# A mixture-of-experts kernel whose first pair takes three shared chunks ahead of its routed quarters

**Profiler page.** How to read it: one execution, slowest core, us unless ns; L and a number is a source line. 1 busy time by engine, 2 the same in 40 slices (tenths; PEclk the granted TensorE clock), 3 DMA queues, 4 the chain that set the end, 5 groups by cost and what they waited for, 6 DMA issues and landing times.

```text
span 433.0 us, 8037 instructions
## 1 busy us (share of the span) xinstructions
PE 422.3 (98%) x3054; PEld 395.0 (91%) x3054; DVE 282.7 (65%) x369; ACT 230.1 (53%) x302; POOL 4.9 (1%) x9
## 2 busy tenths in 40 slices
PE   6899999999999999999999999999999999999995
PEld 4899999999999999999999999999999999999995
DVE  6898684876667476576567847477656656665552
ACT  5686574555556445464545645346554544555431
POOL 3100000000000000000000000000000000000000
PEclk9999999999999999999999999999999999999999
DMA  4774442283444344124545323424334444332001
GB/s 156 309 254 164 180 182 88 97 324 117 156 137 152 127 145 147 66 81 148 195 145 173 103 99 110 145 81 145 136 100 149 167 146 147 95 124 74 2 0 50
DMA packets 14077, 58.62 MB, mean 135 GB/s; under 512 B 1377, under 2 KB 3681, under 8 KB 14049
## 3 DMA queue, kind: packets, MB, share of 16 engines
q1 hardware_dynamic: 14048, 58.24, 38.7%
HBM read 56.14 MB, written 2.10 MB: 134 GB/s over the span
## 4 chain that ended last, share of the span: by engine, by line
PE 96%; DVE 1%; DMA 1%; ACT 0%; issue 0%; SPq 0%
PE out_ps L528 10%; PE out_ps L527 10%; PE gate_ps L526 10%; PE out_ps L526 10%; PE gate_ps L527 10%; PE gate_ps L528 10%; PE up_ps L527 10%; PE up_ps L526 10%; PE up_ps L528 10%; PE l_ps L526 1%; PE l_ps L527 1%; PE l_ps L528 1%; DMA x_in<-x 1%; DVE x L420 0%; DVE prob L366 0%
## 5 line engine op out<-in xcount | busy, mean ns | idle before, releaser
L387 DVE TENSOR_TENSOR w_lo<-w_raw,w_hi 128x1536 fp32r<-128x1536 f32 x64 | 112.2, 1753 | 4.8 <-ACT w_hi L289 4.7
L296 ACT ACTIVATE gelu<-gate_ps 128x512 f32<-128x512 f32 x96 | 57.2, 596 | 102.0 <-PE gate_ps L528 102.0
L289 ACT ACTIVATE w_hi<-w_raw 128x1536 fp32r<-128x1536 f32 x64 | 94.7, 1480 | 0.1
L459 DVE SCALAR_TENSOR_TENSOR hid<-gelu,route_w,up_ps 128x512 f32<-128x512 f32 x64 | 47.8, 746 | 71.3 <-PE up_ps L528 45.3
L308 ACT ACTIVATE hid_hi<-hid 128x512 fp32r<-128x512 f32 x96 | 60.6, 631 | 61.4 <-DVE hid L456 43.2
L387 DVE TENSOR_TENSOR hid_lo<-hid,hid_hi 128x512 fp32r<-128x512 f32 x96 | 66.0, 687 | 19.0 <-ACT hid_hi L308 19.0
L528 PE MATMUL out_ps<-hid_hi,w_hi 128*128 128x256 f32 x256 | 72.2, 282 | 0.0
L527 PE MATMUL out_ps<-hid_lo,w_hi 128*128 128x256 f32 x256 | 72.0, 281 | 0.0
L526 PE MATMUL out_ps<-hid_hi,w_lo 128*128 128x256 f32 x256 | 72.0, 281 | 0.0
L526 PE MATMUL gate_ps<-x_hi,w_lo 128*128 128x256 f32 (+1 forms) x256 | 71.4, 279 | 0.1
L527 PE MATMUL gate_ps<-x_lo,w_hi 128*128 128x256 f32 (+1 forms) x256 | 71.1, 278 | 0.0
(11 more groups left out here) (78 smaller groups left out, 616.4 us busy)
## 6 DMA issues: line engine op xcount, KB each, us to landing
w_raw<-experts SPq DMA_DIRECT2D x64, 768.0 KB, 4.4
s_raw<-shared SPq DMA_DIRECT2D x8, 384.0 KB, 3.2
x_in<-x SPq DMA_DIRECT2D x4, 512.0 KB, 4.8
outT<-y SPq DMA_DIRECT2D x8, 256.0 KB, 2.9
small_in<-small SPq DMA_DIRECT2D x1, 293.0 KB, 2.8
base<-base_wT SPq DMA_DIRECT2D x1, 256.0 KB, 4.3
```

The source lines that it names most:

```text
L289: nc.scalar.activation(w_hi[:, r % SPLIT, :], w_raw[:, r % RAW, :], ACT.Copy).then_inc(w_hi_done, 1)
L296: nc.scalar.activation(gelu[:, s % 2, :], gate_ps[s % 2][:], ACT.Gelu_apprx_tanh) \
L387: return nc.vector.tensor_tensor(out, value, hi.bitcast(F32), ALU.subtract)
L459: ins = nc.vector.scalar_tensor_tensor(hid[:, s % 2, :], gelu[:, s % 2, :], w, up_ps[s % 2][:], ALU.mult, ALU.mult)
```

**Starting point.**

| | before |
|---|---|
| timed executions, median (lowest to highest), us | 435.33 (435.17 to 435.81) |
| profiled execution, span from first to last instruction, us | 433.0 |
| PE busy, us (share of the span) | 422.3 (98%) |
| DVE busy, us | 282.7 (65%) |
| ACT busy, us | 230.1 (53%) |
| PE's share of the chain that ended last | 96% |
| mean granted TensorE clock, share of full speed | 0.998 |

**Task.**

```python
def layer0(x, w, W_base, b_base, As, Bs):            # x: 8 items x 256 tokens x 256 features
    out = jnp.einsum('btc,oc->bto', x, W_base) + b_base
    h = jnp.einsum('btc,erc->bter', x, As)
    lora = jnp.einsum('bter,eor,be->bto', h, Bs, w)
    return out + lora * 2.0

def gemma_mlp(x, gate_w, up_w, down_w):               # 256 -> 1024 -> 256
    return (gelu(x @ gate_w) * (x @ up_w)) @ down_w

def layer1(x, router_logits, ...):
    rw = jax.nn.softmax(router_logits, axis=-1)
    w, sel = jax.lax.top_k(rw, 2)
    w = w / w.sum(axis=-1, keepdims=True)             # and a mix with weight 1/12, equal in value
    out = sum over the two picked experts e of an item: w[e] * gemma_mlp(x, gate[e], up[e], down[e])
    return out + gemma_mlp(x, shared_gate, shared_up, shared_down)

x = x + layer0(x, cond_8, W_base, b_base, As, Bs)
x = x + layer1(x, cond_8, ...)                        # cond_8 (8 x 8) is also the router's logits
```

**Modification.** The first pair has an order of its own: S0 S1 S2, then R0 to R5, then S3 and on as before. Chunks 0 to 2 are loaded at once at the start, chunk 0 into its own buffer and chunks 1 and 2 into the fourth slot of the experts' landing buffer, each with a semaphore of its own; the fourth quarter's load waits until they are split. Quarters 0 and 1 and chunks 1 and 2 are split inside the first steps. On VectorE, W0 comes ahead of the softmax and the two picks, both x1 come behind these, and the other six picks and the weights behind x1. The first x is loaded in two transfers, one for each item. The later pairs keep their order. The new semaphores' declarations are left out below.

```diff
@@ -54,10 +54,13 @@
     AHEAD = 2
     TOP = 8
     WARM = 18
+    LEAD = 3
     X_STEP, LORA_STEP, W_STEP, L0_STEP, X1_STEP = 3, 6, 8, 11, 13
 
-    def step_of(r):
-
+    def step_of(r, first=False):
+
+        if first and r < LEAD * PER_S:
+            return LEAD + r
         return (PER_S + 1) * (r // PER_S) + 1 + r % PER_S
 
     def earlier(it):
@@ -67,6 +70,24 @@
     KINDS = []
     for j in range(CHUNKS):
         KINDS += [(True, j)] + [(False, j * PER_S + i) for i in range(PER_S)]
+
+    MIXED = LEAD + LEAD * PER_S
+    FIRST_KINDS = [(True, j) for j in range(LEAD)] + [(False, r) for r in range(LEAD * PER_S)] + KINDS[MIXED:]
+    assert len(FIRST_KINDS) == STEPS and KINDS[MIXED] == (True, LEAD) and LEAD * CW <= CW + QW
+
+    def kinds_of(it):
+        return FIRST_KINDS if isinstance(it, int) and it == 0 else KINDS
+
+    def parts_made_at(s):
+
+        is_shared, n = FIRST_KINDS[s]
+        if s == 0:
+            return [(True, 1), (True, 2)]
+        if s < LEAD:
+            return [(False, s - 1)]
+        if is_shared:
+            return [(True, n + 1)] if n + 1 < CHUNKS else []
+        return [(False, n + AHEAD)] + ([(True, LEAD)] if n == LEAD else [])
 
     ctx = ExitStack()
     with ctx:
@@ -174,6 +197,10 @@
         def cols(start, n):
             return slice(start, start + n) if isinstance(start, int) else bass.ds(start, n)
 
+        def s_landing(j):
+
+            return w_raw[:, RAW - 1, (j - 1) * CW:j * CW] if 1 <= j < LEAD else s_raw[:]
+
         block = ctx.enter_context(nc.Block())
 
 
@@ -182,16 +209,16 @@
             numbers = top_e[:].rearrange("p b n -> p (b n)")
 
             def load_x(it):
-                if earlier(it):
-
-                    sp.wait_ge(x1_done, it * ITEMS)
+                sp.wait_ge(x1_done, it * ITEMS)
                 sp.dma_start(x_in[:].rearrange("p (n t) -> p n t", t=T),
                              x_v[:, cols(it * (ITEMS * KH), ITEMS * KH), :]).then_inc(x_loaded, 16)
 
             def load_shared(j):
-                if j >= 1:
-                    sp.wait_ge(s_lo_done, j)
-                sp.dma_start(s_raw[:], shared[j * P:(j + 1) * P, :]).then_inc(s_loaded, 16)
+                if j < LEAD:
+                    sp.dma_start(s_landing(j), shared[j * P:(j + 1) * P, :]).then_inc(lead_s_loaded[j], 16)
+                else:
+                    sp.wait_ge(s_lo_done, 1 if j == LEAD else j)
+                    sp.dma_start(s_landing(j), shared[j * P:(j + 1) * P, :]).then_inc(s_loaded, 16)
 
             def store_y(it):
                 for m in range(KH):
@@ -212,19 +239,24 @@
                         e = sp.value_load(numbers[0:1, cols(it * (ITEMS * TOP) + item * TOP + choice, 1)],
                                           min_val=0, max_val=E - 1)
                         row = sp.snap(e * (QUARTERS * P))
+                    if first and r == RAW - 1:
+                        sp.wait_ge(s_lo_done, LEAD)
                     if not first or r >= RAW:
 
                         sp.wait_ge(w_lo_done, it * ROUTED + (r - RAW + 1))
                     sp.dma_start(w_raw[:, r % RAW, :], experts[bass.ds(row + (r % QUARTERS) * P, P), :]) \
                       .then_inc(w_loaded[r % RAW], 16)
-                    if first and r % PER_S == PER_S - 1 and 1 + r // PER_S < CHUNKS:
+                    if first and r % PER_S == PER_S - 1 and LEAD <= 1 + r // PER_S < CHUNKS:
                         load_shared(1 + r // PER_S)
 
             sp.dma_start(small_in[:], small).then_inc(small_loaded, 16)
-            load_x(0)
+            for i in range(ITEMS):
+                sp.dma_start(x_in[:, i * IC:(i + 1) * IC].rearrange("p (k t) -> p k t", t=T),
+                             x_v[:, i * KH:(i + 1) * KH, :]).then_inc(first_x_loaded[i], 16)
             sp.dma_start(base[:].rearrange("p (k n) -> p k n", k=KH), base_wT.rearrange("(k p) n -> p k n", p=P)) \
               .then_inc(base_loaded, 16)
-            load_shared(0)
+            for j in range(LEAD):
+                load_shared(j)
             load_pair(0, first=True)
             with sp.Fori(1, PAIRS - 1) as it:
                 load_pair(it)
@@ -259,9 +291,11 @@
 
 
             def x_part(it, i):
-                act.wait_ge(x_loaded, 16 * (it + 1))
                 if earlier(it):
+                    act.wait_ge(x_loaded, 16 * it)
                     act.wait_ge(l0_ready, it * ITEMS)
+                else:
+                    act.wait_ge(first_x_loaded[i], 16)
                 nc.scalar.activation(x_hi[:, i * IC:(i + 1) * IC], x_in[:, i * IC:(i + 1) * IC], ACT.Copy) \
                   .then_inc(x_hi_done, 1)
 
@@ -276,30 +310,38 @@
                 nc.scalar.activation(x1_item(x1_hi, it, i), x1_item(x1, it, i), ACT.Copy).then_inc(x1_hi_done, 1)
 
             def shared_part(j):
-                act.wait_ge(s_loaded, 16 * (j + 1))
-                nc.scalar.activation(s_hi[:, j, :], s_raw[:], ACT.Copy).then_inc(s_hi_done, 1)
+                if j < LEAD:
+                    act.wait_ge(lead_s_loaded[j], 16)
+                else:
+                    act.wait_ge(s_loaded, 16 * (j - LEAD + 1))
+                nc.scalar.activation(s_hi[:, j, :], s_landing(j), ACT.Copy).then_inc(s_hi_done, 1)
 
             def quarter_part(it, r, known_free=False):
                 act.wait_ge(w_loaded[r % RAW], it * (16 * ROUTED // RAW) + 16 * (r // RAW + 1))
 
                 if r >= SPLIT:
-                    act.wait_ge(down_done, it * STEPS + (step_of(r - SPLIT) + 1))
+                    act.wait_ge(down_done, it * STEPS + (step_of(r - SPLIT, first=not earlier(it)) + 1))
                 elif not known_free:
                     act.wait_ge(down_done, it * STEPS + (step_of(r - SPLIT + ROUTED) + 1 - STEPS))
                 nc.scalar.activation(w_hi[:, r % SPLIT, :], w_raw[:, r % RAW, :], ACT.Copy).then_inc(w_hi_done, 1)
 
             def pair(it, first=False, last=False):
-                for s, (is_shared, n) in enumerate(KINDS):
+                for s, (is_shared, n) in enumerate(kinds_of(it)):
                     act.wait_ge(gate_ready, it * STEPS + (s + 1))
                     if not first or s >= 2:
                         act.wait_ge(hid_done, it * STEPS + (s - 1))
                     nc.scalar.activation(gelu[:, s % 2, :], gate_ps[s % 2][:], ACT.Gelu_apprx_tanh) \
                       .then_inc(gelu_done, 1)
-                    if is_shared:
-                        if first and n + 1 < CHUNKS:
-                            shared_part(n + 1)
+                    if first and (is_shared or n + AHEAD < ROUTED):
+                        for shared_one, one in parts_made_at(s):
+                            if shared_one:
+                                shared_part(one)
+                            else:
+                                quarter_part(0, one, known_free=True)
+                    elif is_shared:
+                        pass
                     elif n + AHEAD < ROUTED:
-                        quarter_part(it, n + AHEAD, known_free=first)
+                        quarter_part(it, n + AHEAD)
                     elif not last:
                         quarter_part(it + 1, n + AHEAD - ROUTED)
                     act.wait_ge(hid_done, it * STEPS + (s + 1))
@@ -331,10 +373,8 @@
                 w0_part(0, i)
             shared_part(0)
             nc.scalar.activation(table[:, 2:3], table[:, 3:4], ACT.Gelu_apprx_tanh)
-            x1_part(0, 0)
-            quarter_part(0, 0, known_free=True)
-            x1_part(0, 1)
-            quarter_part(0, 1, known_free=True)
+            for i in range(ITEMS):
+                x1_part(0, i)
             pair(0, first=True)
             with act.Fori(1, PAIRS - 1) as it:
                 pair(it)
@@ -428,7 +468,7 @@
 
             def shared_part(j):
                 dve.wait_ge(s_hi_done, j + 1)
-                lo_part(s_lo[:, j, :], s_raw[:], s_hi[:, j, :]).then_inc(s_lo_done, 1)
+                lo_part(s_lo[:, j, :], s_landing(j), s_hi[:, j, :]).then_inc(s_lo_done, 1)
 
             def quarter_part(it, r):
                 dve.wait_ge(w_hi_done, it * ROUTED + (r + 1))
@@ -462,9 +502,14 @@
                     if s == LAG - 1 and not first:
                         for m in range(KH):
                             residual(it - 1, m)
-                    if is_shared:
-                        if first and n + 1 < CHUNKS:
-                            shared_part(n + 1)
+                    if first and (is_shared or n + AHEAD < ROUTED):
+                        for shared_one, one in parts_made_at(s):
+                            if shared_one:
+                                shared_part(one)
+                            else:
+                                quarter_part(0, one)
+                    elif is_shared:
+                        pass
                     elif n + AHEAD < ROUTED:
                         quarter_part(it, n + AHEAD)
                     elif not last:
@@ -495,21 +540,20 @@
```

(25 more changed lines are left out.)

**Forecast.** TensorE was taken as the bound, without waits from 17.88 us on in the kernel before. Its second step starting 1.5 us later gave 435.33 + 1.5 = 436.8 us, range 435.9 to 437.8.

**Effect.** Slower: a run takes 0.57% more time than it did.

The changed kernel takes 438.00 us (median of 4 executions, 437.96 to 438.56) against 435.25 us before (4 executions, 434.26 to 435.81): 2.75 us more. The ratio on record is 1.0057 with a 95% interval of 1.0032 to 1.0082 (the ratios given here are those on record; the two medians alone would give 1.0063). The change makes the kernel slower, by about 0.6%.

What follows compares the result with a forecast made beforehand.

Steps and rivals of the forecast that it cites:

- The wait behind S0: TensorE between S0 and S1: idle some 2.4 us, S1's low part standing behind everything in VectorE's program.
- The front's gain: Before S0: item 0's x1 at about 10.9 instead of 11.73, so S0's products end some 0.7 us earlier.
- Nothing later to win or lose: From the second step on: VectorE is ahead again, so nothing further is lost and nothing given back.
- The sum: Whole kernel: 435.33 us plus 1.5 us for the later second step gives 436.8 us.

**Why the prediction was right in direction and short in size.**

The forecast was 436.8 us, within 435.9 to 437.8; the median of 438.00 lies 1.2 us above it, and 0.2 above the range.

The main cause of the slowdown is that the first pair's second step is now S1 (the second shared chunk), whose chunk is split inside step 0, behind the first step's results: TensorE stood from 18.62 (its last matmul of S0) to 21.01 us. In the kernel before it had gone on into a routed quarter, split ahead, 0.33 us after its last matmul of S0 began (17.55 to 17.88). With chunk 1 split ahead and all else as changed, S1 began at 18.74, the last sums began 1.92 us earlier, and the kernel took 435.88 us, level with the kernel before on the same chip (ratio 0.9998, interval 0.9971 to 1.0025). Its last sums still began 1.48 us later than in the trace of the kernel before; that trace has the full clock until the last sums, and of the 18 executions of the kernel before that stand beside this one only one had a mean clock of 1.000 (433.97 us), the others 0.990 to 0.996.

**The wait behind S0: right.** The forecast was an idle time of 2.4 us between S0 and S1; from the last matmul's start to the next it is 2.39, and the view of waits gives 2.1. As forecast, the wait came from the place of the split behind step 0's hid. The forecast's sum of the other six picks, the weights, hid (the first step's product) and the low part described the order in which VectorE ran (17.02 to 20.86), but picks and weights were not what could be saved: moved behind step 0, they brought S1 forward by only 0.24 us, because hid then waits for S0's up product instead.

**The front's gain: wrong, and the step that failed.** The forecast was that W0 (base weight plus LoRA), made ahead of softmax and picks, would bring item 0's x1 (the sum that the first step reads) forward to 10.9 us and the end of S0 forward by 0.7 us. x1 began at 12.68, and the second half of S0 began at 17.25 instead of 16.24, 1.0 us later. The forecast went through VectorE's order with the durations of the kernel before, and two of these terms were too small. mixed_b_lo (the low part of the LoRA's mixed B) was taken as 0.42 us and took 1.46, since x in two loads let GpSimd begin its x_lo at 5.39, ahead of it, instead of 5.95. And prob (the softmax's last product) was taken as the 0.77 us of the kernel before and took 1.59, as W0's new place put it beside GpSimd's s_lo. With GpSimd made to wait until both operations were done, they took 0.42 and 0.23 us, x1 began at 11.00, and S1 at 19.57, where the forecast had 10.9 and 19.4; that profiled execution, at a granted clock of 1.00, took 436.54 us. So even the 0.77 of before was no cost of prob: it ran beside GpSimd's first x_lo there (from 5.95 us, 1.28 us for one), and ended just behind it, at 7.31.

A third term hides behind these two: the layer-0 product, whose durations the forecast took from a trace at full clock. In the changed kernel it ran at half clock, and its first item was through at about 12.4 us, so x1 could hardly have begun before that even with the two operations short. With chunk 1 split ahead, GpSimd made to wait and the product at half clock, x1 began at 12.17. So x1 was held twice over, and the agreement of 11.00 with the forecast's 10.9 needed the full clock. The four executions with GpSimd made to wait have a median of 437.56 us, only 0.44 below the changed kernel's, which suggests that GpSimd's share in a usual execution is smaller than that one trace shows; how large it is stays open.

**The mechanism of these two terms.** In every trace of this case, a VectorE subtraction or product with two inputs in SBUF that began while a GpSimd subtraction ran ended behind it by about the time of its own work: 0.08 to 0.09 us for 128x64, 0.28 for 128x256, 0.54 to 0.56 for 128x512 (W0's low part, 1.35 us instead of 0.69, once GpSimd had been made to wait and its x_lo ran beside it). A single-input one (RECIPROCAL 0.20 us) or one that reads PSUM (W0's addition, 0.69 us, beside GpSimd's second x_lo) kept its length. The Trainium skill's page SBUF — State Buffer, section Who interferes with whom, states this rule: such a VectorE instruction and a GpSimd instruction that reads SBUF contend, and whichever issues second blocks until the first finishes. The traces agree, with 1.46 us against 0.42 and 1.59 against 0.23.

**Nothing later to win or lose: right, nearly.** The second step came 3.13 us later than before, the last sums 3.40 us. The other 0.27 us collects in the first steps without a wait that the trace shows; where it comes from is open.

**The sum.** The forecast of 1.5 us was made of 0.7 gained and some 2.2 lost. In the traces it is 1.0 lost and 2.1 lost (the wait of 2.39 against 0.33), 3.1 together, as measured at the second step (3.13). The timed medians differ by 2.75; that they differ by less than the last sums do was seen in the profiled spans too (2.6), where the stores of the one execution of before ended 0.8 us later behind the sums than those of after. If that holds for the medians was not tried. Nor is it known whether the timed executions of the kernel before had the full clock of that trace.

**What to carry to other kernels.**

When a step is moved forward, what makes its operands must move with it: a step that was harmless as third becomes a wait as second if its split stands behind the first one's results on an in-order engine. A row's duration is no price until one has seen what ran beside it: the 0.77 us of prob were two thirds waiting for GpSimd, and a load that came earlier started GpSimd earlier, onto a subtraction that it had just missed before. And when a queue stands in front of a wait, ask what the operation would wait for without the queue, since only the difference can be saved. Last, moving one engine's work out of the way of another can put it in the way of the next operation: with GpSimd made to wait, its x_lo held W0's low part instead (1.35 us for 0.69).

**What the runs showed of the hardware that was not expected.**

A VectorE operation that GpSimd holds up shows no idle time in the trace. It is drawn as a long operation, 1.46 us for a subtraction of 128x256 that takes 0.42, and the sign is an end that lies behind GpSimd's by no more than the operation's own work (0.08 us for 128x64 to 0.56 us for 128x512). It goes the other way too: with chunk 1 split ahead, GpSimd's second x_lo followed its first straight away, while the held mixed_b_lo did its work, and took 1.46 us instead of 1.28.

The granted clock fell to half in the layer-0 product of the changed kernel (from about 9.0 to 12.4 us), where in the kernel before's profiled execution it stayed at 1.00. In the changed kernel TensorE had been idle from 6.3 to 7.09 and from 8.0 to 9.52 us, in the kernel before from 7.0 to 10.05, so the length of the idle time alone does not tell when it falls. In the changed kernel the fall cost little: the first item's product was through at about 12.4 us, before the picks were (x1 began at 12.68). With GpSimd made to wait and chunk 1 split ahead, x1 waited 1.23 us for the product at half clock. Executions of one and the same kernel differed in this: with GpSimd made to wait, one had a mean clock of 1.0 and 436.54 us, the other three 0.994 to 0.996 and 437.31 to 438.20 us.
